# Node stage of a graph network kernel: one input accumulated by a transfer, roots first, the last product on ScalarE

### What is the reference?

```
h_nodes = _mlp(nodes, self_layers)            # stored as self_out, times 1 + eps
aggr = segment_sum(messages, r)               # stored in three parts: node_sums, aggr_src0, aggr_src1
y = _mlp(h_nodes + eps * h_nodes + aggr, node_layers)
    # per layer: relu(x @ W + b), then (x - m) * rsqrt(v + 1e-6) * g + beta; widths 64 -> 128 -> 64
out = _layernorm(x + y)                       # (z - m) / sqrt(v + 1e-5)
```

### What was edited?

The second aggregate was accumulated onto the first by a transfer; now the self output is accumulated onto it as well, behind a wait for the first accumulation, and VectorE has one add in place of two. The last product of the output norm goes from one VectorE operation to eight ScalarE copies with a scale per partition. ScalarE's list of a round is put in a new order: the three square roots ahead of the copy of transposed rows, squares of the round before, the relu of u, the last product, squares of u, final squares, and the hidden relus last. On VectorE the sum of u's squares (L1380) goes ahead of the hidden variance (L1341), and the norm of r-3 (L1391) ahead of the reciprocal for the hidden layer (L1353). The centred rows get a buffer of their own (`e_c`).

```diff
@@ SyncE
-                        sp.wait_ge(e_step, 2 * (r - 1))
+                        sp.wait_ge(e_step, r - 1)
                     sp.dma_start(e_agg[b], agg_g[0][:, nodes(r), :]).then_inc(self_loaded[b], 16)
-                    for t, a in ((e_sum, nsum_g), (e_self, self_g)):
-                        sp.dma_start(t[b], a[:, nodes(r), :]).then_inc(e_loaded[b], 16)
+                    sp.dma_start(e_sum[b], nsum_g[:, nodes(r), :]).then_inc(e_loaded[b], 16)
@@ GpSimd
                 pool.dma_start(e_agg[b], agg_g[1][:, nodes(r), :], accum_op=ALU.add).then_inc(e_added[b], 16)
+                pool.wait_ge(e_added[b], 16 * (r - b + 1))
+                passed()
+                pool.dma_start(e_agg[b], self_g[:, nodes(r), :], accum_op=ALU.add).then_inc(e_added[b], 16)
@@ ScalarE
+            def final_norm(y, b):
+                if live(y, NROUNDS):
+                    act.wait_ge(f_norm, 2 * y + 2)
+                    if later(y, 2):
+                        act.wait_ge(out_freed, y - 1)
+                    for q in range(NS * Q):
+                        ins = nc.scalar.activation(e_out[b][:, q, :], e_c[b][:, q, :], ACT.Copy, scale=f_rs_t[:, q:q + 1])
+                    ins.then_inc(masked, 1)
             def node_round(r, b):
                 mean_squares(NODE, r - 2, b)
-                transposed_rows(NODE, r)
                 u_dev(NODE, r - 3)
                 hidden_dev(NODE, r - 2)
+                final_dev(r - 4)
+                transposed_rows(NODE, r)
+                squares(NODE, r - 1, 1 - b)
                 relu(NODE, r - 2, b)
-                final_dev(r - 4)
-                hidden(NODE, r, b)
-                squares(NODE, r, b)
+                final_norm(r - 4, b)
                 u_squares(NODE, r - 2, b)
                 final_squares(r - 3, 1 - b)
+                hidden(NODE, r, b)
@@ VectorE
-                    V.tensor_tensor(e_sum[b], e_sum[b], e_agg[b], ALU.add).then_inc(e_step, 1)
...
-                    V.tensor_tensor(e_x[b], e_sum[b], e_self[b], ALU.add).then_inc(e_step, 1)
+                    V.tensor_tensor(e_x[b], e_sum[b], e_agg[b], ALU.add).then_inc(e_step, 1)
...
-                    V.tensor_tensor(e_out[b], e_y[b], bc(f_rs_t, D), ALU.mult).then_inc(f_norm, 1)
@@ VectorE, node_round
                 node_inputs(r, b)
+                u_vars(NODE, r - 3, o)
                 hidden_var(NODE, r - 2, b)
-                u_vars(NODE, r - 3, o)
                 hidden_var_0(NODE, r - 2)
                 final_vars(r - 4, b)
                 u_rs(NODE, r - 3)
+                norm(NODE, r - 3, o, e_y[o], lambda: None)
                 hidden_rs(NODE, r - 2)
-                norm(NODE, r - 3, o, e_y[o], lambda: None)
                 scale_hidden(NODE, r - 2, b)
...
                 final_centre(r - 3, o)
-                final_norm(r - 4, b)
```

More of the change, by code:

```diff
@@ L229, in build_program @@
         used[0] = 0
-        e_sum, e_self, e_x1, e_sq, e_out = ([carve(NS * Q, D) for _ in range(2)] for _ in range(5))
+        e_sum, e_x1, e_sq, e_out, e_c = ([carve(NS * Q, D) for _ in range(2)] for _ in range(5))
         used[0] = max(used[0], for_messages)
@@ L603, in node_round @@
                 if live(y, NROUNDS):
-                    sp.wait_ge(f_norm, 3 * (y + 1))
+                    sp.wait_ge(masked, CHUNKS * GROUPS + y + 1)
                     for p0, p1 in ((0, 112), (112, FULL)):
@@ L786, in _, with add_inputs @@
             rounds(pool, NROUNDS, LEAD_N, 0, self_gathers)
-            def second_sums(r, b):
+            def add_inputs(r, b):
                 pool.wait_ge(self_loaded[b], 16 * ((NROUNDS + 1 - b) // 2) + 8 * (r - b + 2))
@@ L791, in second_sums @@
                 pool.dma_start(e_agg[b], agg_g[1][:, nodes(r), :], accum_op=ALU.add).then_inc(e_added[b], 16)
-            rounds(pool, NROUNDS, LEAD_N, 0, second_sums)
+                pool.wait_ge(e_added[b], 16 * (r - b + 1))
+                passed()
+                pool.dma_start(e_agg[b], self_g[:, nodes(r), :], accum_op=ALU.add).then_inc(e_added[b], 16)
+            rounds(pool, NROUNDS, LEAD_N, 0, add_inputs)
         @program.scalar
@@ L996, in final_squares @@
                     if later(y, 2):
-                        act.wait_ge(f_norm, 3 * (y - 2) + 1)
-                    nc.scalar.activation(e_sq[b], e_y[b], ACT.Square).then_inc(f_sq, 1)
+                        act.wait_ge(f_norm, 2 * (y - 2) + 1)
+                    nc.scalar.activation(e_sq[b], e_c[b], ACT.Square).then_inc(f_sq, 1)
             def final_dev(y):
                 if live(y, NROUNDS):
-                    act.wait_ge(f_norm, 3 * y + 1)
+                    act.wait_ge(f_norm, 2 * y + 1)
                     if later(y, 1):
-                        act.wait_ge(f_norm, 3 * (y - 1) + 2)
+                        act.wait_ge(f_norm, 2 * (y - 1) + 2)
                     nc.scalar.activation(f_sd_t, f_v2, ACT.Sqrt, bias=eps_out[:, 0:1], scale=1.0 / D).then_inc(f_sd, 1)
+            def final_norm(y, b):
[6 more added lines that the diff above has]
+                    ins.then_inc(masked, 1)
             def node_round(r, b):
                 mean_squares(NODE, r - 2, b)
-                transposed_rows(NODE, r)
                 u_dev(NODE, r - 3)
                 hidden_dev(NODE, r - 2)
+                final_dev(r - 4)
+                transposed_rows(NODE, r)
+                squares(NODE, r - 1, 1 - b)
                 relu(NODE, r - 2, b)
-                final_dev(r - 4)
-                hidden(NODE, r, b)
-                squares(NODE, r, b)
+                final_norm(r - 4, b)
                 u_squares(NODE, r - 2, b)
                 final_squares(r - 3, 1 - b)
+                hidden(NODE, r, b)
             rounds(act, NROUNDS, LEAD_N, N_TAIL, node_round)
@@ L1545, in node_inputs @@
                 if live(r, NROUNDS):
-                    dve.wait_ge(e_loaded[b], 16 * (r - b + 2))
-                    dve.wait_ge(e_added[b], 8 * (r - b + 2))
-                    V.tensor_tensor(e_sum[b], e_sum[b], e_agg[b], ALU.add).then_inc(e_step, 1)
+                    dve.wait_ge(e_loaded[b], 8 * (r - b + 2))
+                    dve.wait_ge(e_added[b], 16 * (r - b + 2))
                     if later(r, 2):
                         dve.wait_ge(t_done, NODE[0] + NS * (r - 1))
-                    elif NODE[0]:
+                    else:
                         dve.wait_ge(t_done, NODE[0])
-                    dve.wait_ge(e_step, 2 * r + 1)
-                    V.tensor_tensor(e_x[b], e_sum[b], e_self[b], ALU.add).then_inc(e_step, 1)
+                    V.tensor_tensor(e_x[b], e_sum[b], e_agg[b], ALU.add).then_inc(e_step, 1)
             def residual(y, b):
@@ L1570, in final_centre @@
                     dve.wait_ge(f_row, 3 * y + 2)
-                    V.scalar_tensor_tensor(e_y[b], bc(f_mn, D), -1.0 / D, e_y[b], ALU.mult, ALU.add).then_inc(f_row, 1)
+                    if later(y, 2):
+                        dve.wait_ge(masked, CHUNKS * GROUPS + y - 1)
+                    V.scalar_tensor_tensor(e_c[b], bc(f_mn, D), -1.0 / D, e_y[b], ALU.mult, ALU.add).then_inc(f_row, 1)
             def final_vars(y, b):
@@ L1582, in final_rs @@
                     dve.wait_ge(f_sd, y + 1)
+                    if later(y, 1):
+                        dve.wait_ge(masked, CHUNKS * GROUPS + y)
                     V.reciprocal(f_rs_t, f_sd_t).then_inc(f_norm, 1)
[L1585 to L1589, removed]
-                    V.tensor_tensor(e_out[b], e_y[b], bc(f_rs_t, D), ALU.mult).then_inc(f_norm, 1)
             def node_round(r, b):
@@ L1827, in node_round @@
                 if live(r, NROUNDS):
-                    pe.wait_ge(e_step, 2 * (r + 1))
+                    pe.wait_ge(e_step, r + 1)
                 pair_transposes(NODE, r, e_x[b])
```

### Where does the old version spend its time?

The page is one execution under the profiler, slowest core; times in us unless marked ns, Lnnn a source line. Parts: engine busy times, 40 slices in busy tenths (PEclk is TensorE's granted clock), DMA queues, the critical chain, the costliest instruction groups (busy, mean ns, idle before and its releaser), DMA issues. The chain is left out here.

```text
span 7628.1 us, 113842 instructions
## 1 busy us (share of the span) xinstructions
PE 3103.4 (41%) x14164; PEld 2244.3 (29%) x14164; DVE 4875.3 (64%) x14887; ACT 1230.3 (16%) x3141; POOL 5314.8 (70%) x5181
## 2 busy tenths in 40 slices
PE   6653301111111111111111111218788888588776
PEld 1110001111111111111111111117677777476666
DVE  8966645445455455444544555658888888688788
ACT  0000000000000000000000001224444444355444
POOL 7767777777777777777777777776888887776000
PEclk7655555555555555555555555556666666788787
DMA  4433223333333343343333434544444444555554
GB/s 130 143 98 64 62 58 86 83 75 85 78 80 81 79 85 84 74 86 77 81 86 78 81 85 89 113 97 80 77 79 77 77 77 63 123 150 134 147 144 117
DMA packets 1240097, 697.98 MB, mean 92 GB/s; under 512 B 836746, under 2 KB 1101930, under 8 KB 1239268
## 3 DMA queue, kind: packets, MB, share of 16 engines
q0 software_dynamic: 215680, 193.40, 17.8%
q1 hardware_dynamic: 576559, 340.12, 15.5%
q10 hardware_dynamic: 447478, 161.13, 8.9%
HBM read 409.09 MB, written 304.10 MB: 93 GB/s over the span
## 5 line engine op out<-in xcount | busy, mean ns | idle before, releaser
L694 POOL DMA_INDIRECT got<-run_sums,idx x3528 | 3377.8, 957 | 1106.8 <-issue 1076.1
L1261 DVE TENSOR_TENSOR got<-got,weight 128x256 f32<-128x256 f32 x882 | 376.1, 426 | 1481.5 <-DMA got<-run_sums,idx 1476.4
L1177 DVE SCALAR_TENSOR_TENSOR sums<-sums,same,got 128x64 f32<-128x64 f32 x3528 | 1007.8, 286 | 397.0 <-DVE got L1263 39.1
L1691 PE MATMUL ps<-first_row_t 128*128 128x64 f32 x784 | 270.3, 448 | 1648.7 <-DVE first_row_t L1156 1648.7
L881 ACT ACTIVATE late<-sums,end 128x64 f32<-128x64 f32 x392 | 104.2, 336 | 4933.6 <-DVE sums L1177 4933.6
L1691 PE MATMUL ps<-late,first_row_t 128*128 128x64 f32 x784 | 270.3, 448 | 1322.3 <-DVE first_row_t L1156 1314.9
L763 POOL DMA_INDIRECT aggr_src<-xw,m_add x392 | 646.2, 1648 | 141.6 <-issue 89.2
L1691 PEld LDWEIGHTS ps<-first_row_t 128*128 128x128 f32 x784 | 196.6, 312 | 1722.4 <-DVE first_row_t L1156 1722.4
L1691 PEld LDWEIGHTS ps<-late,first_row_t 128*128 128x128 f32 x784 | 196.6, 312 | 1396.0 <-DVE first_row_t L1156 1388.2
L1759 PE MATMUL ps<-lo_iota,hi_iota 128*128 128x392 f16 x1568 | 582.6, 382 | 0.0
L753 POOL DMA_INDIRECT xw<-run_sums,m_src x392 | 446.1, 1138 | 143.7 <-issue 117.9
(11 more groups left out here) (262 smaller groups left out, 7599.9 us busy)
## 6 DMA issues: line engine op xcount, KB each, us to landing
run_sums<-sums SPq DMA_DIRECT2D x882, 128.0 KB, 2.4
got<-run_sums,idx POOLq DMA_INDIRECT x3528
step_dst<-dst_vals ACTq DMA_DIRECT2D x392, 64.0 KB
late<-dst_vals ACTq DMA_DIRECT2D x392, 64.0 KB
dst_x<-step_sum ACTq DMA_DIRECT2D x784, 32.0 KB
aggr_src<-zeros ACTq DMA_DIRECT2D x28, 896.0 KB
totals<-xw SPq DMA_DIRECT2D x196, 128.0 KB
src_x<-got SPq DMA_DIRECT2D x14, 896.0 KB, 4.0
```

The lines of the kernel that those rows point to most:

```text
L694: pool.indirect_dma_start(got[b][:, t, :], None, table, OFF(ap=idx[b][:, t:t + 1], axis=0)).then_inc(gathered[b][t // CH], 16)
L1177: V.scalar_tensor_tensor(sums[b][:, t, :], prev, same[:, ds(g * U + t, 1)], rows_s[:, t - c * CH, :], ALU.mult, ALU.add).then_inc(scanned, 1)
L1261: V.tensor_tensor(rows_c, rows_c, bc(step_weight[:, at], D), ALU.mult).then_inc(scaled, 1)
L1691: M(ps_step[h % 2], step_hot[h % 2], step_x[h], start=True, stop=True).then_inc(step_mm, 1)
```

### How long did it take before?

| what | value |
|---|---|
| time, median of 3 | 7622.75 us (7621.09 to 7627.26) |
| profiled execution, its span | 7629.95 us, 7628.1 us |
| first and last input add (L1548) of 49 rounds, start | 7073.8 us, 7587.5 us |
| 7200 to 7300 us: PE, DVE, ACT busy | 78.54, 90.13, 48.78 us |
| 7200 to 7300 us: granted clock of TensorE | 0.81 |
| mean squares (L922), two in a round, mean of one | 169 ns |
| load by SyncE of aggr_src, us to landing | 2.7 |
| accumulation by GpSimd of aggr_src, us to landing | 4.1 |

### What did the forecast say?

VectorE, with a loop through ScalarE, was taken to bound the node stage: rounds of about 9.6 us, from 10.7. Saved: 1.1 x 49 = 54, less 6 for start and drain, 48 us; 7575 us, range 7545 to 7602.

### Did it help?

The kernel needs nearly the same time, 0.44% less.

The changed kernel took 7588.27 us (median of 5 runs, 7584.39 to 7590.29), the kernel before 7621.09 us over its 5 runs: a ratio of 0.9956, 95% interval 0.9942 to 0.9971. That is 33 us or 0.44% faster. The profiled execution spans 7582.8 us.

The account below looks back on a forecast made before the run.

Parts of the forecast that it names:

- 1.07 of idle time: VectorE in the node stage: idling for roots, 0.72 us and 0.35 us a round, most of it removed by roots first.
- The two passes: VectorE in the node stage: second input add and last product move off, 0.60 us each, a little more for the add.
- VectorE alone: Node stage: VectorE's need per round without the two passes and most root waits, about 8.5 us.
- VectorE's stretch from hidden variance to the end of the centring: Node round on VectorE: 8.9 us before, less 0.60 for the moved sum and 1.07 of root waits, 7.2 to 7.5.
- A loop from VectorE's last centring over final squares, hidden relus and mean squares back to the hidden variance: ScalarE's new order in the node stage: roughly 0.1 + 0.52 + 1.27 + 0.25 = 2.1 us; round about 9.6 us.
- The round before: Node stage of the kernel before: a round lasts about 10.7 us, with VectorE setting the pace.
- Start about 5 us: Start of the node stage: the second accumulation lengthens the transfer chain by about 4 us, costing about 5 us.
- drain 1 to 2 us: End of the node stage: the drain adds 1 to 2 us.
- The two accumulations cost nothing in the middle: Node-stage transfers: chain of some 9 us plus about 4; two buffers give 19 us, so cost only at the start.
- TensorE losing its clock, the way to a slower kernel: Node stage: ScalarE's pieces delay relus, TensorE waits and loses clock; rounds 11 us, 7645 us; chance of slower 0.05.

### Why the time fell by 33 us and not by 48

The forecast was 7575 us (7545 to 7602), faster; the kernel took 7588.27 us, from 7621.09. Direction and range held; the amount was smaller than forecast, and where it comes from was told only in part.

"The stage" is here the time from the last bias pass of the stage ahead to the end of the span, and "a round" the mean distance of the input add's starts between 7200 and 7500 us.

**The main cause.** In the kernel before, ScalarE's square roots stood in its list behind a copy that waited for TensorE's transposes, and these for VectorE's input adds. VectorE idled 0.72 and 0.35 us a round for the roots. With the roots put ahead of that copy, and nothing else changed in the kernel before, the two reciprocals that use them showed no idle time, the stage went from 566.0 to 530.8 us and the time to 0.9945 of before. The whole change has 531.0 us and 0.9956. Moving the hidden relus last, alone, left the stage at 569.4 us. That the roots alone bring as much as the whole change is a coincidence of sizes: the rest of the change has gains and costs, and they cancel.

**The round, term by term.** In the kernel before, the two reciprocals start 1.42 and 1.03 us after the operation in front of them, and 0.60 us in the kernel with roots first alone; the waits were thus worth 1.25 us (forecast 1.07 of idle time). The two passes are 1.32 us, as forecast. That leaves 11.05 - 1.25 - 1.32 = 8.48 us, and about 8.5 was forecast for VectorE alone. The changed kernel's VectorE needs 9.27 us without its wait for the mean squares: 0.79 us more, a term that the forecast put at nothing. That wait adds 0.86 us, counted from start to start (about 1.1 was forecast), and the round is 10.13 us.

**VectorE's own work in the new order, the term that was mis-sized.** The forecast subtracted the moved passes and the waits, and left out that the change puts short operations of VectorE directly ahead of those that need their results. First, the sum of u's squares no longer stands behind the hidden variance: from L1353 to L1360, which needs it, the trace of the changed kernel shows 0.45 us with nothing in between, where in the kernel before the sum started 0.14 us behind the variance. With the step behind L1360 (0.15 us, before 0.07 us) this costs 0.39 us a round. Second, the norm stands between the two reciprocals and no longer behind both: 0.30 us from the start of L1397 to that of the norm L1403, and 0.31 us from L1365 to its scaling (7302.44 to 7302.75), where the kernel before took 0.31 us for both reciprocals together (7314.28 to 7314.59, the last step 0.12 us). This costs another 0.31 us a round. So VectorE's stretch from hidden variance to the end of the centring, forecast at 7.2 to 7.5 us, measured 8.05 us, and with the 1.97 us of the loop below the round is 10.0 us in this stretch and 10.13 in the mean, not 9.6.

The same term is seen where VectorE waits for no other engine: with the whole new order and both passes back on VectorE the round was 10.55 us, beside 11.05 - 1.25 = 9.80 us for the old list without its waits. That accounts for this kernel's stage (542.5 us) being 11.7 us longer than that with roots first alone (530.8 us). VectorE's two moves were not taken back in a run of their own.

**Two passes taken off VectorE, said to be worth 0.60 us a round each and a little more.** Under the new order they were worth far less. With the last product back on VectorE the round was 10.13 us as with the change, and the ratio to before 0.9954; with the second add back it was 10.13 us again and 0.9946. Either pass alone fits into a wait of 0.78 us that the new order makes. Only with both back did the round rise, to 10.55 us: the two passes, some 1.3 us of VectorE's time, bought 0.42 us. The forecast took the loop as the round's bound, but did not draw from it that either pass could have stayed.

**A loop from VectorE's last centring over final squares, hidden relus and mean squares back to the hidden variance, forecast at 2.1 us.** This was right: 1.97 us in the trace, and the idle time at its end was 0.78 us. With the mean squares moved ahead of the hidden relus that fell to 0.21 us, the stage to 509.9 us and the time to 0.9915 of before. So about 21 us of what the change could have brought were given back in this loop.

**The round before, taken as 10.7 us.** It was 11.05 us in the middle of the stage; 10.7 is the mean of the whole stage with its quicker first rounds. By luck this hid part of the miss: saved were 0.92 us a round in the middle and 0.83 us over the stage (513.7 and 474.1 us from first to last add, by 48), where 1.1 was forecast.

**Start about 5 us, drain 1 to 2 us.** Measured 3.7 us at the start (the first add 15.4 us after the self stage's last bias pass, 11.7 before) and about 1 us at the end (from the start of the last round's first add to the end of the span 41.5 us, 40.6 before). In sum: 39.6 - 3.7 - 0.9 = 35.0 us of stage. The two accumulations cost nothing in the middle, as forecast: no wait for a transfer ahead of the add shows between 7200 and 7500 us.

**TensorE losing its clock, the way to a slower kernel.** It did not happen: the granted clock in 7200 to 7500 us was 0.87 after and 0.81 before.

### What carries over to other kernels?

Before work is moved off an engine that is 90% busy, read what its idle time waits for: a short operation that stands in another engine's list behind something unrelated can be moved ahead for nothing, and here that alone gave as much as the whole change (0.9945 of the time before, beside 0.9956). A pass taken off an engine is worth its time only while no loop through a second engine sets the round; look for the wait that appears next, and ask what stands between its two ends. When operations of one engine are put in a new order, keep an independent one between a short operation and the one that needs its result: such neighbours cost 0.7 us a round here.

### What did the runs show of the hardware that was not expected?

In the kernel before, a 128x8 reciprocal of 0.20 us on VectorE let an unrelated operation start 0.12 us after its own start; in the changed kernel one that waits for its result starts only after 0.30 us. A long operation shows it too: 128x512 passes start 0.60 us apart where the second needs nothing of the first, and 0.72 us apart from the first input add to the second, which reads its sum. The Trainium skill, page "VectorE: DVE Perf Modes", section "The DRAIN you can't avoid", tells of eight copies that took the same time with a semaphore after each as with one after the last, and concludes that the semaphore costs nothing extra there. For these operations the trace does not agree: a wait for the neighbour's result costs about 0.18 us behind the reciprocal and 0.12 us behind the add.

The transfers got slower side by side. Median time to landing, before in 7200 to 7600 us and after in 7150 to 7500 us: the load of aggr_src 2.7 and 4.0 us, of node_sums 2.9 and 4.5 us, the first accumulation 4.1 and 4.2 us; the new second accumulation took 5.0 us. The DMA share rose from 0.55 to 0.69 in 7200 to 7500 us. The bytes to load are the same; the accumulation takes the place of a load of 3.6 us. It is not the shorter round: with the second add back on VectorE and only one accumulation, the round was 10.13 us as well, and in 7200 to 7500 us the share was 0.60 and the two loads took 2.7 and 2.9 us.
